# Two transformer layers with a routed expert sweep: the second batch's router in six parts, statistics by pairs of tiles

## The edit

VectorE's program alone is touched. `router_groups` and `router_weights` are cut into six functions, which hold the same operations in the same order. For the first batch all six are called one after the other in the same place as before; for the second batch one is called in each of the units 10 to 15, where before the first half ran in unit 10 and the second in unit 11. In `second_batch_chain` each pair of tiles gets its statistics right behind its residual in k = 2, and the variances follow there; before, all four statistics and the variances ran at k = norm_at - 1, which is 3 in layer 0 and 2 in layer 1. The first batch's statistics for layer 1 are taken two tiles in unit 18 and two in unit 19, where before all four ran in unit 19.

```diff
                 if c == 7:
                     if layer == 0:
-                        router_groups(0)
-                        router_weights(0)
+                        for part in ROUTER:
+                            part(0)
                     context_lo(layer, 1, 0)
...
                 if k == 2:
                     for pair in range(2):
                         residual(layer, 1, pair)
+                        dve.wait_ge(resid_done, TILES * layer + TPB + 2 * pair + 2)
+                        for j in range(2):
+                            statistics(TPB + 2 * pair + j)
+                    variances(1)
                 if k == norm_at - 1:
-                    dve.wait_ge(resid_done, TILES * (layer + 1))
-                    for t in tiles_of(1):
-                        statistics(t)
-                    variances(1)
                     root(2 * layer + 1, 1)
...
-            def router_groups(half):
+            def router_scores(half):
...
+            def router_ranks(half):
+                fl = {n: v[:, :, :, :].rearrange("p t g w -> p (t g) w") for n, v in RG.items()}
                 step(dve.tensor_tensor(fl["a"][:, :, :], fl["a"][:, :, :], fl["b"][:, :, :], ALU.max))
...
+            def router_candidates(half):
                 step(dve.tensor_reduce(RKG[:, :, :], CG[:, 0], AX.X, ALU.add))
...
-            def router_weights(half):
+            def router_picks(half):
...
+            def router_marks(half):
                 for t in range(TPB):
                     own.done(dve.match_replace(PICKED[:, t, :], TOP[:, t, :], CAND[:, t, :], CHOSEN))
                 after_own()
+
+            def router_weights(half):
                 step(dve.scalar_tensor_tensor(R["w"][:, :, :], PICKED[:, :, 0:EXPERTS], CHOSEN, sc[:, :, :],
                                               ALU.is_equal, ALU.mult))
...
+            ROUTER = (router_scores, router_ranks, router_candidates, router_picks, router_marks, router_weights)
...
-                if n == 10:
-                    router_groups(1)
-                if n == 11:
-                    router_weights(1)
+                if 10 <= n < 16:
+                    ROUTER[n - 10](1)
+                if n == 18:
+                    dve.wait_ge(y_added, TPB * MOE_UNITS)
+                if n in (18, 19):
+                    for j in range(2):
+                        statistics(2 * (n - 18) + j)
                 if n == 19:
-                    dve.wait_ge(y_added, TPB * MOE_UNITS)
-                    for t in tiles_of(0):
-                        statistics(t)
                     variances(0)
                     root(2, 0)
```

## The program it belongs to

```python
def _route(x, gate_weight, expert_bias):
    scores = sigmoid(x @ gate_weight.T)                  # 16 experts
    biased = scores + expert_bias[None, :]
    top2, _ = top_k(biased.reshape(T, 4, 4), 2)          # 4 groups of 4
    _, gidx = top_k(top2.sum(-1), 2)                     # the best 2 groups
    masked = where(emask > 0, biased, -inf)
    _, sel = top_k(masked, 4)                            # 4 experts of those groups
    w = take_along_axis(scores, sel, axis=1)
    return (w / (w.sum(-1, keepdims=True) + 1e-20) * 2.5, sel)

x = x + _L0_attn_ref(_layernorm(x), ...)
x = x + _L0_ffn_ref(_layernorm(x), ...)    # sum over experts of w_e * down(silu(gate x) * up x), and a shared one
x = x + _L1_attn_ref(_layernorm(x), ...)
x = x + _L1_ffn_ref(_layernorm(x), ...)
```

## The kernel as it stood

| | |
|---|---|
| time, median of 3 runs | 567.06 us (566.84 to 569.15) |
| the profiled execution's own time, and its span | 569.68 us, 568.0 us |
| mean granted TensorE clock | 0.965 |
| busy: TensorE matmul | 521.9 us, 92% |
| busy: VectorE | 365.7 us, 64% |
| busy: ScalarE | 332.3 us, 59% |
| busy: GpSimd | 272.9 us, 48% |
| chain that ended last, share of TensorE, VectorE, ScalarE | 70%, 16%, 7% |
| four statistics of a batch in one piece, VectorE (line 701) | 1.41 us |
| four normalised tiles, VectorE (line 720), layer 0, second batch | 4.06 us |
| ScalarE's wait for the variances there (line 1071) | 1.57 us |

### Its profile

The page is one execution under the profiler, slowest core; times in us unless marked ns, Lnnn a source line. Parts: engine busy times, 40 slices in busy tenths (PEclk is TensorE's granted clock), DMA queues, the critical chain, the costliest instruction groups (busy, mean ns, idle before and its releaser), DMA issues.

```text
span 568.0 us, 9502 instructions
## 1 busy us (share of the span) xinstructions
PE 521.9 (92%) x3272; PEld 393.4 (69%) x3272; DVE 365.7 (64%) x963; ACT 332.3 (59%) x601; POOL 272.9 (48%) x287
## 2 busy tenths in 40 slices
PE   6889999999998898989999999798899998898996
PEld 6756665566543597878878888577577674577885
DVE  3787777876773468496486556966777776427242
ACT  4147777877686645635464444374577767665441
POOL 8176353343240256658957577332423223245473
PEclk9979999999999999989999999897999999999799
DMA  7200000000100022222332223000000000003122
GB/s 270 97 2 1 1 10 1 2 0 18 41 0 29 27 85 84 63 78 68 100 92 77 84 84 93 20 1 1 1 2 1 1 2 1 2 29 84 57 57 74
DMA packets 10414, 24.69 MB, mean 43 GB/s; under 512 B 1664, under 2 KB 3200, under 8 KB 10368
## 3 DMA queue, kind: packets, MB, share of 16 engines
q1 hardware_dynamic: 10368, 24.10, 13.7%
HBM read 23.04 MB, written 1.05 MB: 42 GB/s over the span
## 4 chain that ended last, share of the span: by engine, by line
PE 70%; DVE 16%; ACT 7%; issue 4%; POOL 2%; DMA 0%; DVEq 0%; ACTq 0%
PE psum L332 12%; PE psum L334 11%; PE psum L333 11%; PE psum L459 10%; PE psum L482 9%; PE psum L469 8%; PE psum L394 5%; DVE maxes L785 2%; DVE normed L720 2%; ACT probsT L1118 2%; PE psum L338 2%; DVE masked_scores L791 2%; DVE resid L987 2%; PE psum L630 1%; PE psum L446 1%
## 5 line engine op out<-in xcount | busy, mean ns | idle before, releaser
L1118 ACT ACTIVATE probsT<-psum 128x512 f32<-128x512 f32 (+3 forms) x256 | 128.7, 520 | 72.0 <-PE psum L469 70.1
L1296 POOL TENSOR_TENSOR we_lo<-stage_w,we_hi 128x768 fp32r<-128x768 f32 x46 | 85.5, 1859 | 86.8 <-ACT we_hi L1183 86.4
L459 PE MATMUL psum<-kT,qT 128*128 128x512 f32 (+3 forms) x256 | 108.5, 429 | 12.8 <-DVE maxes L791 5.4
L785 DVE TENSOR_REDUCE maxes<-psum 128x1 f32<-128x512 f32 x128 | 85.9, 686 | 31.7 <-PE psum L459 30.5
L469 PE MATMUL psum<-qT,kT 128*128 128x512 f32 (+3 forms) x256 | 96.8, 389 | 5.0 <-ACT probsT L1118 4.4
L459 PEld LDWEIGHTS psum<-kT,qT 128*128 128x128 f32 x256 | 50.1, 196 | 50.3 <-DVE maxes L785 24.3
L791 DVE CUSTOM_DVE_ANT_0 masked_scores<-psum,causal_mask 128x128 f32<-128x128 f32 (+3 forms) x128 | 60.8, 487 | 29.8 <-PE psum L459 29.0
L332 PE MATMUL psum<-xT_hi,we_hi 128*128 128x512 f32 x184 | 75.1, 408 | 0.0
L333 PE MATMUL psum<-xT_lo,we_hi 128*128 128x512 f32 x184 | 73.4, 399 | 0.0
L334 PE MATMUL psum<-xT_hi,we_lo 128*128 128x512 f32 x184 | 73.4, 399 | 0.0
L469 PEld LDWEIGHTS psum<-qT,kT 128*128 128x128 f32 x256 | 49.3, 194 | 27.8 <-ACT probsT L1118 14.1
(11 more groups left out here) (142 smaller groups left out, 1042.7 us busy)
## 6 DMA issues: line engine op xcount, KB each, us to landing
stage_w<-in_stream_w SPq DMA_DIRECT2D x46, 384.0 KB, 3.0
stage_qkv<-in_wqkv SPq DMA_DIRECT2D x2, 768.0 KB, 6.6
resid<-in_x SPq DMA_DIRECT2D x2, 512.0 KB, 5.6
out<-resid SPq DMA_DIRECT2D x8, 128.0 KB, 2.0
b_qkv<-in_bqkv SPq DMA_DIRECT2D x2, 384.0 KB, 5.5
stage_wo<-in_wo SPq DMA_DIRECT2D x2, 256.0 KB, 6.7
b_o<-in_bo SPq DMA_DIRECT2D x2, 128.0 KB, 5.7
rope_tables<-in_rope SPq DMA_DIRECT2D x1, 256.0 KB, 8.3
```

What stands on the lines that cost most here:

```text
L459: mm = pe.matmul(PS[:, BANK_S1[u % 2], 0:keys], QT[g % 2][:, h // 2, qt * P:(qt + 1) * P], KT[g % 2][:, h, 0:keys], start=True, stop=True)
L785: dve.tensor_reduce(MX[g % 2][:, h, qt:qt + 1], PS[:, BANK_S1[u % 2], 0:keys], AX.X, ALU.max).then_inc(s1_reduced, 1)
L1118: act.activation(PT[:, u % NRING, q0:SEQ], PS[:, BANK_S2[u % 2], q0:SEQ], ACT.Exp, scale=SCALE).then_inc(exp_done, 1)
L1296: pool.tensor_tensor(WE[n % WRING][1][:, :], stage_w[n % 2][:, :], WE[n % WRING][0][:, :].bitcast(F32), ALU.subtract).then_inc(we_lo, 1)
```

## Timing with the edit

The kernel now needs 1.5% less time.

The changed kernel takes 560.15 us (median of 4 runs, 559.23 to 560.81) against 568.11 us for the kernel before (4 runs, 566.84 to 569.66). The ratio is 0.9854 with a 95% interval of 0.9828 to 0.9881.

A forecast was written before the change was run, and what follows sets the result against it. TensorE was taken to set the time in the two expert sweeps, except where it waits for VectorE. Gains of 4.1 + 1.8 + 0.7 + 0.6 = 7.2 us, less about 0.4 us, gave 560.3 us, range 557.3 to 563.3.

The forecast's parts named there:

- The second batch's statistics in layer 0: Layer 0, unit 2: statistics fit idle time, ScalarE stops waiting 1.6 us, gaps before TensorE's products nearly close; 1.8 us gained.
- The router's gap: Second batch's router, cut up: TensorE's 2.55 us gap goes, with 1.5 us of half clock behind it; together 4.1 us.
- The other parts are shorter: Router parts beyond the two longest: shorter than those, whose summed lateness of 1.3 us stays under the 1.9 us absorbed.
- The forecast's own way to no gain: Units 10 to 12: late parts pile up, several 1 to 2 us gaps with clock loss replace one; about 568.5 us.
- The first batch's statistics: For layer 1: two of four (0.7 us) leave unit 19, and the gap of 1.69 us shrinks by 0.7 us.
- Layer 1's second batch: One pair of statistics fills a wait for the projection, and the gap of 2.87 us shrinks by 0.6 us.
- if the clock stayed up: Behind the last gap: if it falls short enough to keep the clock up, 2 to 3 us more gained.
- an allowance of 0.4 us: Taken off the summed gains of 7.2 us: about 0.4 us for adds that come a little late.

## Afterwards

### Why the prediction came out right, and where its steps were off

The main cause of the outcome is shown: VectorE work was moved out of the units in which TensorE waited for VectorE's adds and into units with idle VectorE time. In layer 0's expert sweep TensorE's waits for those adds fell from 6.1 to 3.2 us, and the sweep from 156.9 to 152.1 us. With the router in six parts alone the sweep was 2.3 us shorter; with the statistics moved alone, 2.7 us; with both, 4.8 us. The forecast was 560.3 us, from a starting time of 567.06 us, and the time 560.15 us, but four terms of the sum were off and offset one another.

- **The second batch's statistics in layer 0, forecast 1.8 us, measured 2.40 us.** The reason held: ScalarE's root no longer waited for the variances, so Silu and the adds came earlier and the gaps of 0.22 and 1.65 us closed. The term was too small. The wait alone brought the next `hidden` 1.55 us earlier. That both gaps closed altogether took something more: the four normalised tiles behind needed 2.54 us in place of 4.06 us, as they began at a point where only two of them, and not three, were stretched until a GpSimd operation had ended. And the two gaps were worth 2.4 us, not 1.87 us: as matmuls overlap in the records (0.40 us long, 0.23 us apart) and start up again slowly, each costs about 0.25 us more than the idle time in its row.
- **The router's gap, forecast 4.1 us (a gap of 2.55 us and 1.5 us of half clock behind it), measured 4.17 us from unit 10 to unit 15.** The size was right and the split of it was not: the half clock was not a cost on top of VectorE's lateness. With the router back in two pieces and the statistics left moved, the gap of 2.55 us came back with a full clock behind it and a second gap of 1.20 us, and the same 4.2 us were lost. The price was VectorE's lateness; in the kernel before, half of TensorE's clock was lost inside a wait that was due anyway.
- **"The other parts are shorter": this step failed.** The lateness was summed for the two longest parts from durations that the operations had had at their old place. The sixth part took 2.3 us there and 5.9 us in unit 15, because GpSimd ran without a pause there, with two weight splits for layer 1, of 3.5 and 1.3 us, on top of its usual work. That made a new gap of 1.51 us and gave 1.8 us back. With that part moved to unit 17, or with GpSimd's splits moved to units 7 and 8 and VectorE's program untouched, it took 2.4 us and the gap was gone. The forecast's own way to no gain, lateness that piles up through units 10 to 12, did not come; late adds came in unit 15, from this one part.
- **The first batch's statistics, forecast 0.7 us, measured nothing.** The gap stayed at 1.69 us. Two statistics did leave the unit, but the add of the epsilon that follows them then began while GpSimd was making the low part of the hidden values, and it took 0.78 us in place of 0.17 us. It ended 3.91 us after the unit's `hidden` began (284.03 less 280.12), against 3.95 us before (288.51 less 284.56). In the kernel before it was not stretched, but ended only 0.08 us after the same GpSimd operation; in the changed kernel GpSimd's end set it, and took back the 0.6 us. With all statistics and variances one unit earlier the gap closed entirely and the sweep was 2.1 us shorter; there the normalised tiles also took 2.54 us in place of 4.07 us.
- **Layer 1's second batch, forecast 0.6 us and 2 to 3 us more if the clock stayed up.** The gap fell from 2.87 to 2.23 us, as forecast. The clock did fall behind it, but for a shorter time (0.79 in the mean of the 8 us from 516 to 524, against 0.57 from 524 to 532 before), which brought another 1.2 us that the sum did not have. Five of the six traces with this gap show the same, a feed-forward of 52.1 to 52.2 us against 54.0 us in the two traces with the longer gap. In the sixth, of the run with the statistics alone, the gap of 2.23 us had full clock behind it and this stage was 3.4 us shorter than before: 2.8 us beyond the gap itself, as forecast for the case that the clock stayed up. So the clock behind a gap cannot be read from the gap's length.

Two of these terms missed in one direction (2.5 us too much promised, of which an allowance of 0.4 us covered part) and two in the other (1.8 us too little). Together the steps promised 6.8 us and the two expert stages gave 6.6 us, 4.8 us in the sweep and 1.8 us in layer 1's feed-forward. That the sum came so near is luck, and that the median came within 0.15 us is luck again: it fell by 8.0 us, from 568.11 us, where 6.8 us from 567.06 us had been forecast. In a second set of runs of the same two kernels it fell by 4.8 us, from 568.23 to 563.43 us, which is just above the forecast range of 557.3 to 563.3 us.

The remaining difference is layer 1's attention, whose instructions the change does not touch: 2.6 us shorter in the first trace after. In a second trace of the same changed kernel it was shorter by another 1.95 us, at a mean granted clock of 0.97 where the kernel before had 0.93, and the kernel with the statistics alone had 155.0 us at 0.92. So it varies between executions of one kernel. Whether the change also moves it is open: the kernel with the router alone in six parts had 150.9 us, the six traces with the six parts 149.3 to 153.7 us, and the two with the router in two pieces 153.8 and 155.0 us. The whole times go with the granted clock: in the second set of the changed kernel, four executions at 0.964 to 0.970 took 563.4 to 564.2 us and two at 0.978 and 0.979 took 558.8 and 559.7 us. That is how the same kernel stood at a ratio of 0.9854 in one set of runs and at 0.9899 in another.

On the stretched operations the Trainium skill has a rule (SBUF — State Buffer, Who interferes with whom): VectorE and GpSimd share a pair of SBUF ports, held by whichever instruction comes first until it ends, and a VectorE instruction needs it when it has two SBUF inputs or runs in a mode that uses both ports. The traces agree: the operations with two SBUF inputs (1.08 and 1.05 us) and the tensor_scalar operations (1.47, 1.74 and 0.78 us) ended within 0.1 us of the end of a GpSimd instruction, while the reduction and the reciprocal kept their 0.2 us. Which of the two reasons holds for the tensor_scalar operations no run here shows.

### What to carry to other kernels

Work that is cut up to fit into idle time must be costed at its new place: look there for what the engine that shares its ports is doing, and put the sensitive operations (two SBUF inputs, tensor_scalar) where that engine pauses. A part that leaves a unit gives nothing if the next operation then ends at another engine's end; moving the whole chain one unit earlier gave 2.1 us where moving half of it gave none (part of the 2.1 us came from the tiles behind it, which then met less of GpSimd's work). And where executions of one kernel differ by 5 us through the granted clock, judge a 2 us edit by the stage in the trace (here the same to 0.1 us in two traces of one kernel), not by the whole time.

### What the runs showed of the hardware

- A gap of 2.55 us of TensorE was followed by a clock of 0.50 in the kernel before and by full clock in the kernel with the statistics alone, at the same place of the program. A gap of 2.23 us in layer 1 was followed by a mean of 0.79 over 8 us in the changed kernel and by full clock in the one with the statistics alone.
- Four tensor_scalar operations of 128 x 256 took 2.54, 4.06 or 5.36 us in a row. Unstretched, one takes 0.40 us; two, three and three of the four were stretched, to between 0.58 and 1.95 us, and each of these ended 0.15 us after a GpSimd operation.
- On ScalarE the load of a table for the root took 1.28 us, from 281.94, and the root itself began at 283.23. The Trainium skill (ScalarE: Activation LUTs, What ACT_TABLE_LOAD costs) puts the load at about 1283 ns, which the trace bears out, and a drain of about 1380 ns with it. Here the measurement differs: ScalarE's copy before the load had ended at 281.92, and the root began 0.01 us after the load, so that the switch took 1.3 us.
